# Token rows turned by a transposing transfer, and the hidden tail's products of halves in one stack

## What was changed

The rows of a tile are loaded turned, straight into `zt16`, by a transposing transfer; token numbers and gates come by a small transfer of their own into `aim_in`. The eight transposes and ScalarE's copy go. The loads are split in three: rows and up weights wait for the up products of tile k - 2, the down weights for its down products, and each weight load has its own semaphore. For the tail, the 42 units are laid out as 32 + 10, three times over (3 x 32 + 3 x 10 = 126 rows): high halves of hidden units against high halves of weights, high against low, low against high, so that one product for each 128 rows of the tile replaces two. GpSimd mixes high and low parts of the tail's weights once for each expert; ScalarE makes two more small copies a tile. The diff, without the declarations and with headings in words:

```diff
@@ the down weights of the tail, and the constants of the tail @@
+QUAD = P // 4
+REST = HID - FULL * P - QUAD
+    low = HALF + QUAD
+    c[QUAD:HALF, C_WMIX] = 1.0
+    c[low + REST:low + 2 * REST, C_WMIX] = 1.0
+    c[HALF:low, C_HMIX] = -1.0
+    c[low + 2 * REST:low + 3 * REST, C_HMIX] = -1.0
...
-PIECES = 2 * HC + 1
+PIECES = 2 * HC
...
@@ sync: loads @@
-            def load_expert(k, half, par, least):
+            def load_rows(k, half, par, least):
+                first = sp.value_load(row_tab[0:1, at(k)], min_val=0, max_val=E * REGION)
+                if least >= 2:
+                    sp.wait_ge(f_up, (k - 1) * HC)
+                    sp.wait_ge(f_aim, k - 1)
+                hold(sp, s_held[3])
+                rows = z_dram[bass.ds(first, SLOTS), :]
+                sp.dma_start_transpose(zt16[par][:, :, :], rows[:, 0:W].bitcast(F16)).then_inc(f_z[par], 16)
+                sp.dma_start(aim_in[par][:, :, :], rows[:, W:W + 2].rearrange("(s p) c -> p s c", p=P)
+                             ).then_inc(f_tok[par], 16)
+            def load_up(k, half, par, least):
+                e = sp.value_load(exp_tab[0:1, at(k)], min_val=0, max_val=E - 1)
+                new = sp.value_load(new_tab[0:1, at(k)], min_val=0, max_val=1)
+                if least >= 2:
+                    sp.wait_ge(f_up, (k - 1) * HC)
+                hold(sp, s_held[3])
+                sp.dma_start(w12[par][:, :, :, :].rearrange("p k a h -> p (k a h)"),
+                             w12_dram[bass.ds(e, 1)].rearrange("o p k a h -> p (o k a h)"), cond=new
+                             ).then_inc(f_w[par], 16)
+            def load_down(k, half, par, least):
                 e = sp.value_load(exp_tab[0:1, at(k)], min_val=0, max_val=E - 1)
                 new = sp.value_load(new_tab[0:1, at(k)], min_val=0, max_val=1)
                 if least >= 2:
                     sp.wait_ge(f_down, (k - 1) * SUB)
                 hold(sp, s_held[3])
-                sp.dma_start(w12[par][:, :, :, :].rearrange("p k a h -> p (k a h)"),
-                             w12_dram[bass.ds(e, 1)].rearrange("o p k a h -> p (o k a h)"), cond=new
-                             ).then_inc(f_w[par], 16)
                 sp.dma_start(w3[par][:, :, :, :].rearrange("p a m c -> p (a m c)"),
                              w3_dram[bass.ds(e, 1)].rearrange("o p a h -> p (o a h)"), cond=new
-                             ).then_inc(f_w[par], 16)
-            def load_rows(k, half, par, least):
-                first = sp.value_load(row_tab[0:1, at(k)], min_val=0, max_val=E * REGION)
-                if least >= 2:
-                    sp.wait_ge(f_turn, k - 1)
-                    sp.wait_ge(f_aim, k - 1)
-                hold(sp, s_held[3])
-                sp.dma_start(z_in[par][:, :, :], z_dram[bass.ds(first, SLOTS), :].rearrange(
-                    "(s p) c -> p s c", p=P)).then_inc(f_z[par], 16)
+                             ).then_inc(f_w3[par], 16)
...
-            firm_tiles(sp, KNOWN, FIRM_TILES, (load_rows, 1), (load_expert, 0))
+            firm_tiles(sp, KNOWN, FIRM_TILES, (load_rows, 0), (load_up, 0), (load_down, 0))
...
@@ gpsimd, keep_weights, between the high halves and the low ones @@
+                if c == 2:
+                    mixed = w_hi[:, FULL * W:HC * W]
+                    nc.gpsimd.tensor_tensor(mixed, mixed, con[:, C_WMIX:C_WMIX + 1].to_broadcast([P, W]),
+                                            ALU.mult).then_inc(s_wmix, 1)
+                    pool.wait_ge(s_wmix, e + 1)
                 nc.gpsimd.tensor_tensor(lo, x, hi, ALU.subtract).then_inc(s_wop, 1)
@@ scalar @@
-            def keep_turned(k, par):
-                act.wait_ge(f_turn, k + 1)
-                nc.scalar.copy(zt16[par][:, :, :, :].rearrange("p k a s -> p (k a s)"), turn16).then_inc(f_zt, 1)
...
-                            nc.scalar.copy(tail16[upper, :], hid[FULL % 2][upper, :]).then_inc(f_hi, 1)
+                            nc.scalar.copy(tail_hi[upper, :], hid[FULL % 2][upper, :]).then_inc(f_hi, 1)
+                            for q in range(2):
+                                nc.scalar.copy(tail16[q * QUAD:(q + 1) * QUAD, :],
+                                               hid[FULL % 2][HALF:HALF + QUAD, :]).then_inc(f_tail, 1)
@@ vector @@
-                            nc.vector.tensor_tensor(tail16[top, :], hid[FULL % 2][upper, :],
-                                                    tail16[upper, :], ALU.subtract).then_inc(f_lo, 1)
+                            nc.vector.scalar_tensor_tensor(
+                                out=tail16[upper, :], in0=tail_hi[upper, :], scalar=con[upper, C_HMIX:C_HMIX + 1],
+                                in1=hid[FULL % 2][upper, :], op0=ALU.mult, op1=ALU.add).then_inc(f_lo, 1)
@@ tensor @@
-            def turn(k, half, par, least):
-                pe.wait_ge(f_z[par], half * 16 + 16)
-                if least >= 1:
-                    pe.wait_ge(f_zt, k)
-                rows = z_in[par][:, :, 0:W].bitcast(F16).rearrange("p s (a k c) -> p s a k c", a=2, k=2)
-                for kk in range(2):
-                    for a in range(2):
-                        for t in range(SUB):
-                            col = (kk * 2 + a) * SLOTS + t * P
-                            mm = nc.tensor.transpose(turn16[:, col:col + P], rows[:, t, a, kk, :], ident16[:, :])
-                mm.then_inc(f_turn, 1)
...
-                pe.wait_ge(f_zt, k + 1)
-                pe.wait_ge(f_w[par], half * 32 + 32)
+                pe.wait_ge(f_z[par], half * 16 + 16)
+                pe.wait_ge(f_w[par], half * 16 + 16)
...
+                pe.wait_ge(f_w3[par], half * 16 + 16)
...
+                            if t == 0:
+                                pe.wait_ge(f_tail, (k + 1) * 2)
                             nc.tensor.matmul(y_bank[t], tail16[:, slots], w3[par][:, 1, m, :],
-                                             start=False, stop=False, skip_group_check=True)
-                            nc.tensor.matmul(y_bank[t], tail16[:, slots], w3[par][:, 0, m, :],
                                              start=False, stop=True, skip_group_check=True).then_inc(f_down, 1)
@@ host: layout of the tail @@
-        w12[:, :, :, tail:tail + HID - FULL * P] = w[:, :, :, FULL * P:HID]
+        w12[:, :, :, tail:tail + QUAD] = w[:, :, :, FULL * P:FULL * P + QUAD]
+        for rest in range(tail + QUAD, tail + QUAD + 3 * REST, REST):
+            w12[:, :, :, rest:rest + REST] = w[:, :, :, FULL * P + QUAD:HID]
...
-    for half in range(2):
-        w3[:, half * HALF:half * HALF + HID - FULL * P, FULL] = w[:, FULL * P:HID]
+    for row in range(0, 3 * QUAD, QUAD):
+        w3[:, row:row + QUAD, FULL] = w[:, FULL * P:FULL * P + QUAD]
+    for row in range(3 * QUAD, 3 * QUAD + 3 * REST, REST):
+        w3[:, row:row + REST, FULL] = w[:, FULL * P + QUAD:HID]
```

More of the change, by code:

```diff
@@ L58 @@
 C_EULER = C_NEG + 1
-NCONST = C_EULER + 1
+C_WMIX = C_EULER + 1
+C_HMIX = C_WMIX + 1
+NCONST = C_HMIX + 1
 def constants():
@@ L375, in build @@
             w3.append(sa(f"w3_{i}", [P, 2, HC, W], F16))
-        z_in = [sa(f"z_in{i}", [P, SUB, ROW]) for i in range(2)]
-        zt16 = [sa(f"zt16_{i}", [P, 2, 2, SLOTS], F16) for i in range(2)]
+        aim_in = [sa(f"aim_in{i}", [P, SUB, 2]) for i in range(2)]
+        zt16 = [sa(f"zt16_{i}", [P, 4, SLOTS], F16) for i in range(2)]
         silu = [sa(f"silu{i}", [P, SLOTS]) for i in range(2)]
@@ L381, in build @@
         tail16 = sa("tail16", [P, SLOTS], F16)
+        tail_hi = sa("tail_hi", [P, SLOTS], F16)
         aim = [sa(f"aim{i}", [P, SUB, 2]) for i in range(EARLY)]
@@ L391, in build @@
         y_bank = [ps[:, 4, t * W:(t + 1) * W] for t in range(SUB)]
-        turn16 = ps[:, 5, :].bitcast(F16)
         s_con = sem("s_con")
@@ L426, in build @@
         s_wld, s_wop, s_wst = sem("s_wld"), sem("s_wop"), sem("s_wst")
+        s_wmix = sem("s_wmix")
         s_prep, s_ln2 = sem("s_prep"), sem("s_ln2")
@@ L435, in build @@
         f_w = [sem("f_w0"), sem("f_w1")]
+        f_w3 = [sem("f_w3_0"), sem("f_w3_1")]
         f_aim = sem("f_aim")
-        f_turn = sem("f_turn")
-        f_zt = sem("f_zt")
+        f_tok = [sem("f_tok0"), sem("f_tok1")]
         f_up = sem("f_up")
@@ L442, in build @@
         f_hi, f_lo = sem("f_hi"), sem("f_lo")
+        f_tail = sem("f_tail")
         f_down = sem("f_down")
@@ L553, in load_first_tiles @@
                 load_rows(1, 0, 1, 1)
-                load_expert(0, 0, 0, 0)
+                load_up(0, 0, 0, 0)
+                load_down(0, 0, 0, 0)
             def load_ahead(k, half, par, least):
-                yield
+                for _ in range(HC + 1):
+                    yield
                 if least + 2 < EARLY:
                     load_rows(k + 2, half + 1, par, least + 2)
-                for _ in range(PIECES - 1):
+                    load_up(k + 2, half + 1, par, least + 2)
+                for _ in range(PIECES - HC - 1):
                     yield
```

(54 more changed lines are left out.)

## The program it belongs to

```python
x = x + xattn(layernorm(x), ctx, ctx, w_proj, b_proj)       # x: (8, 512, 256)
z = layernorm(x)
gate_logits = jnp.einsum('bsd,ed->bse', z, Wg)              # 8 experts, top 2, softmax over the two
h1 = jnp.einsum('bsd,ehd->bseh', z, W1)                     # W1, W2: (8, 682, 256)
h2 = jnp.einsum('bsd,ehd->bseh', z, W2)
hidden = silu(h1) * h2
expert_out = jnp.einsum('bseh,edh->bsed', hidden, W3)       # W3: (8, 256, 682)
out = x + jnp.einsum('bsed,bse->bsd', expert_out, gating)
```

## The kernel as it stood

| | us |
|---|---|
| median of 3 runs | 922.62 (918.77 to 924.19) |
| the profiled execution, its own time | 914.7 |
| its span in the profile | 912.9 |
| PE busy | 804.6 (88%) |
| DVE busy | 604.5 (66%) |
| ACT busy | 550.7 (60%) |
| POOL busy | 462.4 (51%) |

### Its profile

One profiled execution on the slowest core, in us unless ns is written; L12 is line 12 of the kernel. 1 busy time (PEld: TensorE's weight loads), 2 busy tenths in 40 slices (PEclk: granted clock), 3 DMA queues, 4 the chain that ended last, 5 costly groups with the idle time before them and its releaser, 6 DMA issues. The chain is left out here.

```text
span 912.9 us, 20228 instructions
## 1 busy us (share of the span) xinstructions
PE 804.6 (88%) x6712; PEld 499.3 (55%) x6712; DVE 604.5 (66%) x1258; ACT 550.7 (60%) x903; POOL 462.4 (51%) x424
## 2 busy tenths in 40 slices
PE   0478988989899898988989899997999999999995
PEld 0112222223223222322348799996999999999894
DVE  4888988979899897999525475553444444444552
ACT  3268878878788887758763444443444444444442
POOL 4656437797878879676715563222222222222222
PEclk9999999999999999989999999999999999999998
DMA  9484856749494774934454688988775577272722
GB/s 175 133 228 150 210 152 212 162 138 245 148 254 135 249 184 146 204 138 159 131 227 168 197 252 270 287 236 257 241 241 144 145 239 244 46 241 47 243 47 24
DMA packets 72050, 167.77 MB, mean 184 GB/s; under 512 B 11440, under 2 KB 49328, under 8 KB 67376
## 3 DMA queue, kind: packets, MB, share of 16 engines
q1 hardware_dynamic: 58544, 149.03, 53.8%
q0 software_dynamic: 13440, 17.90, 9.9%
HBM read 129.45 MB, written 42.55 MB: 188 GB/s over the span
## 5 line engine op out<-in xcount | busy, mean ns | idle before, releaser
L952 DVE TENSOR_REDUCE neg_max<-ps 128x2 f16<-128x1024 f32 x256 | 306.7, 1221 | 34.3 <-PE ps L1251 30.7
L818 ACT ACTIVATE probs<-ps 128x1024 f32<-128x1024 f32 x256 | 257.9, 1027 | 79.5 <-PE ps L1264 76.8
L745 POOL DMA_INDIRECT out<-y,aim x72 | 112.2, 1559 | 269.9 <-DVE y L1182 205.6
L1365 PE MATMUL ps<-zt,w 128*128 128x256 f16 x792 | 216.5, 273 | 6.3 <-DMA w<-w_parts 3.0
L1369 PE MATMUL ps<-zt,w 128*128 128x256 f16 x792 | 216.6, 274 | 0.0
L1367 PE MATMUL ps<-zt,w 128*128 128x256 f16 x792 | 216.6, 273 | 0.0
L853 ACT ACTIVATE silu<-ps 128x256 f32<-128x256 f32 x216 | 82.6, 382 | 200.7 <-PE ps L1369 199.5
L1164 DVE SCALAR_TENSOR_TENSOR hid<-ps,silu 128x256 f32<-128x256 f32 x216 | 91.6, 425 | 140.1 <-ACT silu L853 136.9
L1251 PE MATMUL ps<-k_stack,q_stack 48*128 48x512 f16 x512 | 104.8, 408 | 49.6 <-ACT probs L818 30.9
L1279 PE MATMUL ps<-probs,v_ext 128*32 128x512 f32 x1024 | 139.7, 618 | 4.6 <-ACT heads L887 3.5
L1264 PE MATMUL ps<-q_stack,k_stack 49*128 49x512 f16 x512 | 101.9, 397 | 16.1 <-DVE neg_max L952 9.4
(11 more groups left out here) (129 smaller groups left out, 993.7 us busy)
## 6 DMA issues: line engine op xcount, KB each, us to landing
w<-w_parts SPq DMA_DIRECT2D x36, 1408.0 KB
w<-w_parts SPq DMA_DIRECT2D x36, 768.0 KB
w_in<-in_w SPq DMA_DIRECT2D x16, 704.0 KB
z_in<-slots SPq DMA_DIRECT2D x37, 258.0 KB, 7.7
v_ext<-in_v SPq DMA_DIRECT2D x8, 1024.0 KB, 6.4
k_stack<-k SPq DMA_DIRECT2D x48, 128.0 KB, 6.8
q_stack<-qt SPq DMA_DIRECT2D x48, 128.0 KB, 7.3
w_in<-in_w SPq DMA_DIRECT2D x8, 768.0 KB
```

Of the source, the lines that this page charges most:

```text
L745: nc.gpsimd.indirect_dma_start(out=out, out_offset=bass.IndirectOffsetOnAxis(ap=aim[frm][:, t, 0:1].bitcast(U32), axis=0), in_=y[frm][:, t ...
L818: nc.scalar.activation(probs[g % 2][:, j:j + 2, k, :], pair_banks[PLACE["exp", u] % 3], ACT.Exp, scale=0.25).then_inc(s_exp, 1)
L952: nc.vector.tensor_reduce(neg_max[b % 2][:, g, c:c + 9:8], pair_banks[PLACE["max", u] % 3], AX.X, ALU.max, negate=True).then_inc(s_red, 1)
L1365: nc.tensor.matmul(dst, w[:, kk, 1, cols], z16[:, kk, 0, :], start=(kk == 0), stop=False)
```

## Timing with the edit

The kernel now needs 2.6% less time.

| | before | after |
|---|---|---|
| median, us | 921.78 (918.77 to 924.19, 4 runs) | 897.74 (896.09 to 900.10, 4 runs) |
| ratio to before | | 0.9743 (0.9705 to 0.9780) |
| profiled execution, its own time | 914.7 | 896.09 |
| its span | 912.9 | 894.3 |
| PE busy | 804.6 (88%) | 786.5 (88%) |

The kernel is 24.0 us faster. The two profiled executions are only 18.6 us apart, as the one of before was 7.1 us faster than the median of before. So the traces account for 18.6 us, and the rest lies in the spread of before: another series of it ran from 908.5 to 926.1 us.

The account below looks back on a forecast made before the run. The prediction took TensorE, running expert tiles without a gap, to set the end. It summed 922.6 - 23.8 (0.66 us over 36 tiles) + 4 to 6 us given back, about 903 us, range 894 to 922.

Parts of the forecast that it names:

- 0.66 us of TensorE time off every tile: Expert stage: eight transposes (0.44 us) and two of four tail products (half of 0.44 us) leave TensorE in each tile.
- 4 to 6 off for the transfer: Forecast sum: 4 to 6 us added back to 922.6 - 23.8, giving about 903 us.
- The number of tiles: Expert stage: 0.66 us over 36 tiles gives 23.8 us; six early tiles beside the last attention batch may not contribute.
- Time given back to the DMA engines: 580 to 630 us, DMA engines 93% busy: shorter tiles and smaller pieces lose the gain of about nine tiles, 6 us.
- The earlier up weights: Expert stage loads: issuing the up weights earlier helps a little; no size in us given.
- The transfer's own latency: Row loads: turned rows have 14.2 us to land, plain ones take 8.0 median, so half as long again is allowed.
- ScalarE's copies for the tail: Tile end: silu, gate, rounding and two copies take some 2.5 us of 3.3 after the last up product; no wait.

## Looking back

### Why the forecast hit, and where its terms were wrong

**The main cause.** The kernel is faster because TensorE, which has no gaps between most expert tiles, has less to do in each. A tile is 256 rows of one expert; its up products come first, then its down products, the last of which are for the tail of 42 hidden units. The forecast took 0.66 us of TensorE time off every tile, from eight transposes (0.44 us) and two of four tail products (0.22 us). The traces show just this: tiles that took 11.36 us take 10.70. With the loads split in three (rows, up weights and down weights each behind a wait of their own) and nothing else, a tile still takes 11.36; with the turning transfer as well it takes 10.92, and with the new tail too 10.70. In the two traces 16.3 of 18.6 us fall into 29 tiles that lie neither beside the last attention batch nor at the switch, that is, at tiles 11 and 12, where unrolled tiles give way to a loop.

**How much of the closeness is luck.** The forecast summed 23.8 us of TensorE time for 36 tiles and took 4 to 6 off for the transfer. The medians differ by 24.0, which looks like the full sum but is not: the 29 tiles gave 16.3 us in the traces, everything else there 2.3, and the other 5.4 us are that the medians lie further apart than the two traces. Too many tiles were counted, the loss to the transfer and the gain of the split loads were both misjudged, and these errors partly cancel.

**The number of tiles.** The forecast multiplied by all 36 tiles and allowed that the early ones might not give their part. Tiles 0 to 3, which run beside the last attention batch, gave nothing (63.09 us before, 63.74 after), and the two at the switch nothing (29.79 and 29.77). In the loop the gain is smaller than 0.66 too, 0.53 us a tile on average: every second tile takes 10.87 us instead of 10.70, once in each pass of the loop, and tile 31, the last before a second loop, takes 11.91 us where it took 11.67 before. With four tail products the first of these does not happen (10.92 in every tile of the first loop up to tile 30). Two products leave 0.22 us less of queued work behind the last wait of a tile; that this uncovers the loop's own instructions is likely, but was not isolated.

**Time given back to the DMA engines.** The forecast expected the gain of about nine tiles, 6 us, to be lost between 580 and 630 us, where the DMA engines are nearly full and TensorE already lost 3 us of 50. This step failed. The 3 us lay wholly in the last 10 of these 50 us, at the switch; from 580 to 620 us TensorE was busy throughout, at DMA shares up to 1.02. After, seven tiles in a row (4 to 10) ran at 10.70 us, at a DMA share of 1.08 from 530 to 580 us. Time is lost at one place only, the switch from unrolled tiles to the loop, where rows and weights are issued late and VectorE waits for output scatters. Two tiles there take 29.77 us instead of 21.4, a loss of 8.4 us; but before had a loss of 7.1 there already. Net this is 1.3 us given back, not 6. Against the kernel with the split loads alone, which loses nothing there, the 6 us are near in size: turned rows with the old tail lost 6.3 us (28.15 instead of 21.84), but in two tiles and not spread over nine.

**The earlier up weights.** The forecast put this at "a little". That term was mis-sized for the part and right for the whole. With the split loads alone the kernel took 909.54 us against 919.26 and the stall at the switch vanished (22.72 us for its two tiles). There the load queue waits until the padding writes of the sorted table of rows have landed, 8.7 us before and 4.2 with the split loads; with turned rows it is 7.2 again. With turned rows and the new tail present, making the up weights wait again for the down products changed 897.74 us to 898.24, and 0.9 us in the traces from tile 4 on. So at the switch the split's gain of 7.1 us and the transfer's cost of 6.3 to 8.4 cancel. What makes the transfer dear there was not taken apart; by an estimate from the packet times turned rows take 0.7 to 1.1 us more of the 16 DMA engines a tile than plain ones, and their issue holds the load queue for 1.3 to 4.1 us ahead of the weights.

**The transfer's own latency.** The forecast allowed 14.2 us and expected turned rows to arrive in time. They did: 4.0 us at the median, 8.7 at most. On this the Trainium skill, in "Advanced Engine Details and Errata", section "X-Bar Transpose (TRN2)", says that such transfers are as fast as ordinary ones. For the time to landing the traces agree: plain rows took 4.9 us at the median with the split loads alone. (The 7.7 us of before are no fair measure, as both weight loads went out together shortly ahead of the rows there.) For the DMA engines' time the traces speak against it: by an estimate from the packet times 1.5 to 1.8 us of all engines for 262 KB, some 140 to 170 GB/s, against 0.4 to 1.2 us for the plain load. The reserve is thin, too: with the transfer made twice the kernel took 925.16 us.

**ScalarE's copies for the tail.** The forecast expected no wait from two more copies, as all of ScalarE's work would take some 2.5 us of the 3.3 after the last up product. That holds for the whole change, which also takes away the 1.01 us copy of turned rows, though the work takes 3.0 us (695.38 to 698.39 in one tile) and leaves less room than forecast. It does not hold for the new tail alone: in the loop that copy then ends so late that the next tile starts 0.25 us late, by the rows, and the kernel took 920.19 us against 919.26. Unrolled tiles, where the copy ends in time, did get shorter with the new tail alone, mostly to 11.14 us. So in the loop two products fewer are worth something only once ScalarE has less to do. The tail's gain in the whole change, 900.87 to 897.74 us, is about 3 us in different series; the ratios, 0.9788 and 0.9743, give 4, and the traces 2.3 from tile 4 on.

**What stays open.** The medians differ by 24.0 us, the traces by 18.6, because the profiled execution of before was a fast one for its kernel. What sets its spread, 908.5 to 926.1 us in one series, was not traced; the fastest of these had a mean granted clock of 0.989, the slowest 0.968. Turned rows without the split loads were not run, and no run says which part of the split shortens the wait for the padding writes.

### What to carry to other kernels

Where an engine runs without gaps, count the instructions that leave it and multiply, but only over the tiles in which it has no gaps. A part of a change can be worth nothing by itself and its full price beside another part: taking work off the busiest engine pays only if the next one in the chain has room. A transfer that lands in time may still cost through the DMA engines' share and the time for which its issue holds the queue, so check how many full stretches there are and what is issued behind it.

### What the runs showed of the hardware

- A transposing transfer of 256 rows of 1 KB goes out in packets of about 250 bytes (38016 more packets for 36 of them). By an estimate from packet times it keeps all 16 DMA engines busy for 1.5 to 1.8 us, the plain load for 0.4 to 1.2.
- Its issue took SP's queue 1.27 us at the median and up to 4.06 us, the longest from 590.9 us on, where the DMA share was 1.09; that of the plain row load took 0.38 us.
- After the stalls at the switch the granted clock of TensorE fell: 0.70 from 620 to 630 us after, 0.83 from 630 to 640 us before, 1.00 from 530 to 680 us with the split loads alone, which had no stall. After, TensorE stood from about 615 to 621 us and then ran at 0.50 of full speed, the lower of its two levels (1.2 GHz), until about 626:

```profile
616.00:621.00 5.00, 0.00 (x0) 0.00 (x0) 0.32 (x1) 0.00 (x0) 3.09 (x2) 0.83 0.98 336
621.00:624.00 3.00, 2.85 (x14) 2.06 (x15) 0.00 (x0) 0.00 (x0) 0.00 (x0) 0.50 1.19 259
626.00:628.00 2.00, 2.00 (x20) 1.77 (x18) 1.22 (x4) 1.01 (x3) 0.93 (x1) 0.98 0.81 322
```

  The tile that follows the stall took 13.09 us, 2.2 more than the 10.87 of others, with TensorE busy throughout. So a stall costs more than the time in which TensorE stands.
